# Moving step A of a signal ahead of a band split, and a spill ahead of two loads, in a fused dynamic-filter and bottleneck kernel

## The chip, the cores and the metric

The kernel runs on one core of a Trainium2 chip. The metric is the device time of one execution in microseconds (us); three executions of the kernel before took 867.71, 871.10 and 872.25 us, median 871.1.

The engines are called by these names in the profile: PE is TensorE's matmuls and PEld its weight loads, DVE is VectorE, ACT is ScalarE, POOL is GpSimd, SP is the SyncE queue that issues most of the transfers.

## The reference, cut to what matters

The input x is (4, 256, 64, 64) in float32. Layer 0 makes 49 filter weights for each pixel and applies them to the pixel's dilated 7x7 neighbourhood; layer 1 is a bottleneck of three convolutions with batch norms over the whole batch.

```python
# layer 0
k = conv(x, w1, padding 6, rhs_dilation 2) + b1          # 256 -> 128 channels, 7x7
k = conv(k, w2) + b2                                     # 128 -> 49 channels, 1x1
attn = softmax(k, axis=1)
xp = pad(x, 6)
shifts = stack([xp[:, :, 2*u:2*u+64, 2*v:2*v+64] for u in range(7) for v in range(7)], axis=1)
x = einsum('bkchw,bkhw->bchw', shifts, attn)
# layer 1
h = relu(bn(conv1x1(x, v1)));  h = relu(bn(conv3x3(h, v2)));  h = bn(conv1x1(h, v3))
out = relu(h + x)
```

## The kernel before, in words

As the dilation is 2, the picture falls into four pictures of 32 x 32 pixels per batch entry, 16 in all (`STEPS`), called images here. They are handled in 8 pairs (`PAIRS`). The kernel has one long part for layer 0, in which a convolution and an application of filters run side by side, a drain of the last images, and then layer 1. The edits are in the long part.

*The convolution of a pair.* The 7-wide filter is computed in a transformed form with seven points (TWO, ONE, MINUS, HALF1, MHALF, ZERO, INF), over two channel blocks: 14 chunks per pair (`ORDER`, `CHUNKS`). For each chunk a signal, a linear combination of shifted rows of x, is made in `whole`. VectorE makes most of them (`signal`, L1475), GpSimd those of ONE and MINUS (L762). ScalarE rounds a signal into the high half in `ring` (`sig_hi`), GpSimd subtracts to get the low half (`sig_lo`, L767), and TensorE multiplies (`conv_part`, L1074 to L1076). Signals are made four chunks ahead of the multiplication. The buffer `xbuf` is rewritten in place between signals: step A (`a_of`, L1495) on VectorE after the TWO signal of that channel block, then step B (`b_of`, L1504) on VectorE, which makes `pairs2`, then step C (`c_of`, L778) on GpSimd. VectorE adds TensorE's results into `logit` (`combine`, L1552), 17 combinations per pair. For the softmax the rows at the edges of a tile have to be carried to neighbouring partitions: the spill, two DMAs for each half of `logit`'s columns (`spill`, L596 and L597), before `softmax_top`. The weights then go to HBM in band form (`scatter`, L610).

*The application to an image.* For image g the band matrices are read from HBM in two halves (`load_raw`, L629) and x in four parts (`load_xq`, L588). TensorE transposes the bands for each of 8 tiles (`band_T`, L1144) and x (`x_T`, L1160). ScalarE rounds the high half (`bandhi`), VectorE makes the low half (`bandlo`, L1387), and TensorE multiplies in ten units (`unit`, L1074 to L1076 with `band_hi` and `xT_hi`), the last of which, unit 9, needs the bands of tile 7. `proj` (L1192) is the first 1x1 convolution of layer 1.

*The order.* Every engine works through a written-out schedule. A pair takes two halves, `half(q)` for q = 0 to 15; half q holds seven chunks of the convolution of pair q // 2, and image q - 3 (`LAG`). A half is cut into parts 0 to 14, and each engine's function names what it does in each part. Each engine executes its instructions in that order and waits by semaphores for what they need. The SP queue has the same kind of order in its own `half(q)`: a DMA whose condition does not hold yet keeps all that stand behind it waiting.

Around the change, on VectorE, an odd half ends like this: in part 13 the signal of the last slot, which is the TWO signal of channel block 1 of the next pair (L1475, two instructions); in part 14 `bandlo(image, 7)`; then step A of that signal's buffer (L1658 and L1659); then part 0 of the next half with the combination of INF. At q = 1, where there is no image yet, step A stands in part 13 already, behind that combination (L1674 to L1676). TensorE has the transpose of tile 7's bands in part 13 (L1227), and in part 14 unit 6, `proj`, and units 7, 8 and 9 (L1229 to L1232). In the next half's part 0 it has `band_T` of tile 0 of the next image, which needs `load_raw(coming, 0)`, in part 1 `x_T` of its first part, which needs `load_xq(coming, 0)`, and the second half of `raw` from part 6 on.

On SP an odd half issues: `load_xq(image, 2)`, `load_x`, `store_y`, `load_xq(image, 3)`, `load_x`, `load_xq(coming, 0)`, `load_raw(coming, 0)`, `spill(conv, 1)`, `load_xq(coming, 1)`, `load_raw(coming, 1)`. `spill(conv, 1)` waits for the combination before ZERO, which VectorE does in part 10 of the odd half. `spill(conv, 0)` is issued first in the next half (L648).

Of the kernel before, what the change touches and what calls it, by code (L numbers as in the profile page):

```python
# [32 lines left out]
PAIRS = 2 * B  # L33
# [38 lines left out]
SLOTS = CHUNKS // 2  # L72
# [28 lines left out]
def chunk_at(s, point, cb):  # L101
    return CHUNKS * s + ORDER.index((point, cb))
# [5 lines left out]
def signals(k):  # L108

    mine = chunk_of(k)[1] in BY_POOL  # L110
    return sum((chunk_of(i)[1] in BY_POOL) == mine for i in range(k + 1))
# [7 lines left out]
def build(nc, x, w1, b1, w2, b2, v1, g1, c1, v2, g2, c2, v3, g3, c3, out):  # L119
# [6 lines left out]
    with top:  # L126
# [166 lines left out]
        def schedule(q):  # L293


            conv = q // 2 if q < 2 * PAIRS else None
            first = SLOTS * q
            image = q - LAG if 0 <= q - LAG < STEPS else None
            tail = q - LAG - 1 if 0 <= q - LAG - 1 < STEPS else None
            coming = q - LAG + 1 if 0 <= q - LAG + 1 < STEPS else None  # L300
            soft = q // 2 - 1 if q % 2 == 0 and 0 <= q // 2 - 1 < PAIRS else None
            return conv, first, image, tail, coming, soft
# [23 lines left out]
        def xflat(i):  # L326
            return xbuf[:, i % XBUFS, :]
# [8 lines left out]
        def comb(s, i):  # L336
            return COMBOS * s + i + 1
# [102 lines left out]
        for q in range(2 * PAIRS):  # L440
            conv, first, image, tail, coming, soft = schedule(q)
# [86 lines left out]
        def _(sp):  # L528
# [61 lines left out]
            def spill(s, first):  # L590

                sp.wait_ge(comb_done, comb(s, C_ZERO - 1 if first == 1 else C_INF))
                if s:
                    sp.wait_ge(add_done, 2 * s)
                cols = slice(1, 3) if first == 1 else slice(0, 4, 3)
                sp.dma_start(up[0:P - 2, cols, :], logit[2:P, cols, 0:3 * KP]).then_inc(spilled, 16)  # L596
                sp.dma_start(dn[2:P, cols, :], logit[0:P - 2, cols, BANK - 3 * KP:BANK]).then_inc(spilled, 16)  # L597
# [47 lines left out]
            def half(q):  # L645
                conv, first, image, tail, coming, soft = schedule(q)
                if soft is not None:
                    spill(soft, 0)  # L648
                if image is not None:
                    load_xq(image, 2)  # L650
                if q % 2 == 1 and conv is not None:
                    load_x(2 * conv + XBUFS)
                if tail is not None:
                    store_y(tail)
                if image is not None:
                    load_xq(image, 3)
                if soft is not None:
                    scatter(soft, 0)
                last = q == 2 * PAIRS - 1
                if q % 2 == 1 and conv is not None:  # L660
                    load_x(2 * conv + 1 + XBUFS)
                if last:
                    spill(conv, 1)
                    spill(conv, 0)
                if coming is not None:
                    load_xq(coming, 0)
                    load_raw(coming, 0)
                if q % 2 == 1 and conv is not None and not last:
                    spill(conv, 1)
                if soft is not None:  # L670
                    scatter(soft, 1)
                if q == 2 * PAIRS - 1:
                    for pt in range(2):
                        load_xq(DRAIN + 1, pt)
                if coming is not None:
                    load_xq(coming, 1)
                    load_raw(coming, 1)
                if q == 2 * PAIRS - 1:
                    scatter(conv, 0)
# [705 lines left out]
        def _(dve):  # L1385
# [103 lines left out]
            def a_of(i):  # L1489

                s, cb = divmod(i, 2)
                dve.wait_ge(sig_dve, signals(chunk_at(s, TWO, cb)))
                n = 2 * (SH * XC // 2 + 2)
                flat = xflat(i)
                dve.scalar_tensor_tensor(out=flat[:, 0:n], in0=flat[:, 0:n], scalar=-2.0, in1=flat[:, 2:n + 2],  # L1495
                                         op0=ALU.mult, op1=ALU.add).then_inc(a_done, 1)
# [144 lines left out]
            def half(q):  # L1641
                conv, first, image, tail, coming, soft = schedule(q)
                combos = ({10: (C_ONE,), 12: (C_SUM, C_DIFF)} if q % 2 == 0 else
                          {0: (C_TWO, C_TWO + 1), 2: (C_TWO + 2, C_TWO + 3), 4: (C_HALF, C_HALF + 1, C_HALF + 2), 6: (C_HALF + 3,),
                           8: (C_MHALF, C_MHALF + 1), 10: (C_MHALF + 2, C_MHALF + 3), 12: (C_ZERO,)})
                for part in range(2 * SLOTS + 1):
                    if part == 0 and soft:
                        combine(soft, C_INF)
                    if part in (0, 7) and tail is not None:
                        y_out(tail, part // 7)  # L1650
                    if part == 2 * SLOTS and q == 2 * PAIRS - 1:
                        combine(conv, C_INF)
                    if image is not None:
                        for i in image_parts(q, part):
                            image_part(image, i)
                            if i in (9, 12) and q == 2 * PAIRS - 1:
                                (softmax_top if i == 9 else softmax_end)(conv)
                    if part == 2 * SLOTS and image is not None and q % 2 == 1 and conv + 1 < PAIRS:  # L1658
                        a_of(2 * conv + 3)  # L1659
                    if part == 2 and tail is not None:  # L1660
                        x_lo(tail, 1)
                    if conv is not None:
                        for i in combos.get(part, ()):
                            combine(conv, i)
                    if part == 4 and soft is not None:
                        softmax_top(soft)
                    if part == 7 and soft is not None:
                        softmax_end(soft)
                    if conv is not None and part < 2 * SLOTS:
                        if part % 2:  # L1670
                            signal_slot(first + part // 2)
                        if q % 2 == 1 and conv + 1 < PAIRS and part in (7, 9):
                            (a_of if part == 7 else b_of)(2 * conv + 2)
                        if q == 1 and part == 13:  # L1674
                            combine(conv, C_INF)
                            a_of(2 * conv + 3)  # L1676
                        if q % 2 == 0 and conv and part == 1:
                            b_of(2 * conv + 1)
# [115 lines left out]
            for a in range(2):  # L1794
                rows, cols = slice(64 * a, 64 * a + 64), slice(64 * a, 64 * a + 64)
                part = cov[rows, cols]
# [9 lines left out]
            for m in range(32):  # L1806
# [5 lines left out]
                part = x1_place(u)[:, 2 * a:2 * a + 2, h * HALF:(h + 1) * HALF]  # L1812
# [28 lines left out]
```

## Time and profile before

| | |
|---|---|
| executions, us | 867.71, 871.10, 872.25 (median 871.1) |
| the profiled execution, us | 867.71 |
| its span, first to last instruction, us | 865.9 |
| mean granted TensorE clock | 0.983 |
| PE busy | 811.0 us, 94% |
| DVE busy | 650.0 us, 75% |
| ACT busy | 375.9 us, 43% |
| POOL busy | 344.3 us, 40% |

The profile records one execution. Busy time is the time in which at least one instruction of the engine is under way. In a timeline each row gives the start, the duration, the engine, the line and the operands of an instruction, and in square brackets how long its engine sat idle before it and what ended that. Instructions of one engine overlap a little, since the next one is started before the last has written its results. A mean over the span hides the stages: the first 140 us prepare filters and fill the pipeline, the drain begins at about 605 us, layer 1 at about 690 us.

### The profile page before, as it was taken

To read this page: it belongs to the slowest core of one execution; us is meant where nothing else is said; L and a number is where in the kernel's file an instruction comes from. 1 tells how busy PE (TensorE), PEld (TensorE's weight loads), DVE (VectorE), ACT (ScalarE), POOL (GpSimd) and SP (SyncE) were. 2 spreads that over 40 slices of the span, in tenths; PEclk is the share of its full clock that TensorE was granted. 3 is DMA by queue.
4 is the path that set the end of the run, shared out by engine and by line. 5 is a ranking of instruction groups with operands and counts; after the bars stand their busy time and mean duration, and the time that the engine had idled before them with its cause. 6 is when DMAs were issued, how large, how long until landed. Compare 5 with 4: busy or idle time off the path is not lost.

```text
span 865.9 us, 13972 instructions
## 1 busy us (share of the span) xinstructions
PE 811.0 (94%) x5084; PEld 769.9 (89%) x5084; DVE 650.0 (75%) x884; ACT 375.9 (43%) x647; POOL 344.3 (40%) x256
## 2 busy tenths in 40 slices
PE   4997988999999999999999999999979889996796
PEld 4997988999999999999999999999978767775685
DVE  4895888898689589778968977896476667129796
ACT  1432112334344434435344434534256697116396
POOL 3318586385267238527723842772200010006200
PEclk9999999999999999999999999999989989999999
DMA  9920515986894996879499688757299985020598
GB/s 264 374 104 1 98 28 135 216 214 177 185 240 115 247 181 182 208 162 251 108 247 179 172 217 167 202 117 211 64 271 297 233 335 220 0 83 15 184 427 360
DMA packets 249932, 162.18 MB, mean 187 GB/s; under 512 B 191833, under 2 KB 232778, under 8 KB 247178
## 3 DMA queue, kind: packets, MB, share of 16 engines
q1 hardware_dynamic: 241162, 144.52, 63.6%
q10 hardware_dynamic: 8704, 16.78, 5.9%
q8 instruction: 42, 0.69, 0.4%
q14 instruction: 24, 0.20, 0.1%
HBM read 99.48 MB, written 56.36 MB: 180 GB/s over the span
## 4 chain that ended last, share of the span: by engine, by line
PE 78%; DVE 8%; POOL 5%; issue 4%; DMA 2%; ACT 1%; SPq 1%; DVEq 0%; ACTq 0%; POOLq 0%
PE ps L1076 21%; PE ps L1074 21%; PE ps L1075 21%; PE ps L1144 4%; PE ps L1192 4%; PE ps L1160 3%; POOL xbuf L778 2%; PE ps L1099 1%; POOL ring L767 1%; DMA w1raw<-in_L_conv_w 1%; DVE y L1777 1%; POOL whole L762 1%; DVE hT L1387 1%; DVE whole L1475 1%; DVE wsum L1427 1%
## 5 line engine op out<-in xcount | busy, mean ns | idle before, releaser
L767 POOL TENSOR_TENSOR ring<-whole,ring 128x576 fp32r<-128x576 f32 x112 | 186.4, 1669 | 274.5 <-ACT ring L848 274.5
L1074 PE MATMUL ps<-w_hi,ring 128*128 128x336 f32 x832 | 277.7, 334 | 9.5 <-DVE me L1552 7.3
L1076 PE MATMUL ps<-w_hi,ring 128*128 128x336 f32 x832 | 265.1, 319 | 0.0
L1075 PE MATMUL ps<-w_lo,ring 128*128 128x336 f32 x832 | 264.1, 317 | 0.0
L1074 PEld LDWEIGHTS ps<-w_hi,ring 128*128 128x128 f32 x832 | 159.7, 192 | 10.3 <-issue 7.8
L1075 PEld LDWEIGHTS ps<-w_lo,ring 128*128 128x128 f32 x832 | 159.6, 192 | 0.0
L1076 PEld LDWEIGHTS ps<-w_hi,ring 128*128 128x128 f32 x832 | 158.7, 191 | 0.0
L848 ACT ACTIVATE ring<-whole 128x576 fp32r<-128x576 f32 x112 | 87.4, 781 | 107.8 <-POOL whole L762 52.5
L848 ACT ACTIVATE band_hi<-ps 128x320 fp32r<-128x320 f32 (+1 forms) x128 | 53.2, 419 | 128.4 <-PE ps L1144 122.3
L1475 DVE SCALAR_TENSOR_TENSOR whole<-xbuf 128x576 f32<-128x576 f32 x80 | 84.7, 1061 | 14.6 <-POOL ring L767 7.5
L1074 PE MATMUL ps<-band_hi,xT_hi 128*128 128x224 f32 (+2 forms) x320 | 94.7, 296 | 0.0
L1075 PE MATMUL ps<-band_lo,xT_hi 128*128 128x224 f32 (+2 forms) x320 | 93.1, 291 | 0.0
L1076 PE MATMUL ps<-band_hi,xT_lo 128*128 128x224 f32 (+2 forms) x320 | 93.0, 291 | 0.0
L778 POOL TENSOR_TENSOR xbuf<-xbuf 128x1152 f32<-128x1152 f32 x32 | 86.1, 2690 | 1.3
L1387 DVE TENSOR_TENSOR band_lo<-ps,band_hi 128x320 fp32r<-128x320 f32 (+1 forms) x128 | 57.9, 456 | 24.0 <-ACT band_hi L848 23.6
L848 ACT ACTIVATE xT_hi<-ps 128x512 fp32r<-128x512 f32 x64 | 38.2, 598 | 76.5 <-PE ps L1160 76.5
L1552 DVE SCALAR_TENSOR_TENSOR logit<-ps,logit 128x480 f32<-128x480 f32 x80 | 52.2, 653 | 17.8 <-PE ps L1076 14.1
L1074 PE MATMUL ps<-h_hi,v_hi 128*128 128x512 f32 x160 | 64.5, 403 | 0.4 <-DVE x1in L1813 0.4
L1076 PE MATMUL ps<-h_hi,v_lo 128*128 128x512 f32 x160 | 64.4, 403 | 0.0
L1075 PE MATMUL ps<-h_lo,v_hi 128*128 128x512 f32 x160 | 64.2, 401 | 0.0
L1074 PEld LDWEIGHTS ps<-band_hi,xT_hi 128*128 128x128 f32 x320 | 61.5, 192 | 1.4 <-issue 0.2
L1075 PEld LDWEIGHTS ps<-band_lo,xT_hi 128*128 128x128 f32 x320 | 61.6, 192 | 1.2
(165 smaller groups left out, 1355.4 us busy)
## 6 DMA issues: line engine op xcount, KB each, us to landing
xq<-in_x SPq DMA_DIRECT2D x116, 256.0 KB, 4.8
raw<-bands SPq DMA_DIRECT2D x32, 768.0 KB, 6.9
xbuf<-in_x SPq DMA_DIRECT2D x16, 1024.0 KB, 8.7
x_dram<-x ACTq DMA_DIRECT2D x32, 512.0 KB, 5.0
x1in<-x_dram SPq DMA_DIRECT2D x7, 2048.0 KB, 13.0
bands<-wide SPq DMA_DIRECT2D x64, 199.0 KB, 5.8
out<-x1in SPq DMA_DIRECT2D x12, 1024.0 KB, 6.5
w1raw<-in_L_conv_w SPq DMA_DIRECT2D x2, 3136.0 KB, 12.7
```

The costliest lines, as they stand in the source:

```text
L767: pool.tensor_tensor(split(k, 1), positions(whole[:, k % TBUFS, :], 0, 2), split(k, 0).bitcast(F32), ALU.subtract).then_inc(sig_lo_done, 1)
L778: pool.tensor_tensor(a, b, a, ALU.subtract).then_inc(c_done, 1)
L848: return act.activation(dst, src, ACT.Copy)
L1074: pe.matmul(dst, l_hi, r_hi_, start=first, stop=False, **kw)
L1075: pe.matmul(dst, l_hi, r_lo_, start=False, stop=False, **kw)
L1076: return pe.matmul(dst, l_lo, r_hi_, start=False, stop=last, **kw)
L1144: mm = pe.transpose(bank[:, i * P:(i + 1) * P], src, ident[:, :])
L1160: mm = pe.transpose(bank[:, t * C + kb * P:t * C + (kb + 1) * P], src[:, kb, 4 * t:4 * t + 4, g % 2::2], ident[:, :])
L1192: mm = pe.matmul(bank, v1pack[:, cb, :], r[:, cb, :], start=(cb == 0 and j == 0), stop=(cb == CB - 1 and j == 1))
L1387: return dve.tensor_tensor(dst, a, b, ALU.subtract)
L1475: dve.scalar_tensor_tensor(out=dst, in0=a, scalar=factor, in1=b, op0=ALU.mult, op1=ALU.add).then_inc(done, 1)
L1552: dve.scalar_tensor_tensor(out=dst, in0=m, scalar=factor, in1=src, op0=ALU.mult, op1=ALU.add).then_inc(comb_done, 1)
```

## The change

Two orders are changed. On SP, `spill(conv, 1)` of every odd half stands ahead of `load_xq(coming, 0)` and `load_raw(coming, 0)`, not behind them; in the last half the order stays what it was. On VectorE, step A of signal `2 * conv + 3` is done in part 13 of every odd half, behind the signal, as it was at q = 1, and no longer behind `bandlo(image, 7)` in part 14. No instruction is added or taken away.

```diff
@@ SP, half(q)
                 if soft is not None:
                     scatter(soft, 0)
-                last = q == 2 * PAIRS - 1
                 if q % 2 == 1 and conv is not None:
                     load_x(2 * conv + 1 + XBUFS)
-                if last:
                     spill(conv, 1)
-                    spill(conv, 0)
+                    if q == 2 * PAIRS - 1:
+                        spill(conv, 0)
                 if coming is not None:
                     load_xq(coming, 0)
                     load_raw(coming, 0)
-                if q % 2 == 1 and conv is not None and not last:
-                    spill(conv, 1)
                 if soft is not None:
                     scatter(soft, 1)
@@ VectorE, half(q)
                             image_part(image, i)
                             if i in (9, 12) and q == 2 * PAIRS - 1:
                                 (softmax_top if i == 9 else softmax_end)(conv)
-                    if part == 2 * SLOTS and image is not None and q % 2 == 1 and conv + 1 < PAIRS:
-                        a_of(2 * conv + 3)
                     if part == 2 and tail is not None:
                         x_lo(tail, 1)
...
                         if q % 2 == 1 and conv + 1 < PAIRS and part in (7, 9):
                             (a_of if part == 7 else b_of)(2 * conv + 2)
-                        if q == 1 and part == 13:
-                            combine(conv, C_INF)
+                        if q % 2 == 1 and conv + 1 < PAIRS and part == 13:
+                            if q == 1:
+                                combine(conv, C_INF)
                             a_of(2 * conv + 3)
                         if q % 2 == 0 and conv and part == 1:
                             b_of(2 * conv + 1)
```

## Rows read from the trace of the kernel before

**Rows 1.** Busy time by stretch: stretch, sum of us, each engine (instructions), clock, DMA, GB/s.
```profile
210.00:285.00 75.00, 75.00 (x525) 74.16 (x524) 61.21 (x83) 31.82 (x61) 39.06 (x28) 1.00 0.82 192
...
510.00:585.00 75.00, 75.00 (x524) 74.16 (x524) 61.19 (x83) 31.87 (x61) 39.55 (x25) 1.00 0.74 177
```

**Rows 2.** Timeline of VectorE around step A: start us, us, engine, line, operation.
```profile
253.08 0.77 DVE L1475 SCALAR_TENSOR_TENSOR whole<-xbuf,whole 128x576 f32<-128x576 f32 x1
253.76 0.38 DVE L1387 TENSOR_TENSOR band_lo<-ps,band_hi 128x224 fp32r<-128x224 f32 x1
254.06 3.48 DVE L1495 SCALAR_TENSOR_TENSOR xbuf<-xbuf 128x2308 f32<-128x2308 f32 x1
257.46 0.65 DVE L1552 SCALAR_TENSOR_TENSOR logit<-ps,logit 128x480 f32<-128x480 f32 x1
...
554.79 3.47 DVE L1495 SCALAR_TENSOR_TENSOR xbuf<-xbuf 128x2308 f32<-128x2308 f32 x1
```

**Rows 3.** Timeline of TensorE: unit 9's first matmul, and the next band transpose.
```profile
256.16 0.27 PE L1074 MATMUL ps<-band_hi,xT_hi 128*128 128x224 f32 x1
...
256.82 0.38 PE L1144 MATMUL ps<-ident,raw 128*128 128x128 f32 x2
```

**Rows 4.** Timeline of VectorE where GpSimd runs beside it, and the line of step A.
```profile
101.81 1.84 DVE L1475 SCALAR_TENSOR_TENSOR whole<-xbuf,whole 128x576 f32<-128x576 f32 x1
...
238.30 0.76 DVE L1475 SCALAR_TENSOR_TENSOR whole<-xbuf,whole 128x576 f32<-128x576 f32 x1
239.09 2.56 DVE L1495 SCALAR_TENSOR_TENSOR xbuf<-xbuf 128x2308 f32<-128x2308 f32 x1
...
L1495 DVE SCALAR_TENSOR_TENSOR xbuf<-xbuf x16: 2561/2566/3483, 19.4 to 554.8; 128x2308 f32<-128x2308 f32 x16
```

**Rows 5.** Timeline of GpSimd at the same times.
```profile
101.44 1.61 POOL L767 TENSOR_TENSOR ring<-whole,ring 128x576 fp32r<-128x576 f32 x1 [4.62 <-ACT ring L848]
...
240.29 2.65 POOL L767 TENSOR_TENSOR ring<-whole,ring 128x576 fp32r<-128x576 f32 x1 [3.64 <-ACT ring L848]
...
253.31 1.81 POOL L767 TENSOR_TENSOR ring<-whole,ring 128x576 fp32r<-128x576 f32 x1 [0.88 <-ACT ring L848]
255.08 6.62 POOL L778 TENSOR_TENSOR xbuf<-xbuf 128x1152 f32<-128x1152 f32 x2
```

**Rows 6.** Timelines of VectorE and TensorE at a wait in the drain.
```profile
607.31 0.68 DVE L1387 TENSOR_TENSOR xT_lo<-ps,xT_hi 128x512 fp32r<-128x512 f32 x1
...
608.05 0.50 PE L1192 MATMUL ps<-x_hi,v1pack 128*128 128x512 f32 x1 [1.02 <-DVE xT_lo L1387]
608.38 0.40 PE L1192 MATMUL ps<-x_lo,v1pack 128*128 128x512 f32 x1
```

**Rows 7.** Timeline of the SP queue: start and duration of the issue, not of the transfer.
```profile
223.75 1.31 SPq L588 DMA_DIRECT2D xq<-in_x  x2
...
239.14 0.67 SPq L538 DMA_DIRECT2D xbuf<-in_x  x1
242.30 3.71 SPq L588 DMA_DIRECT2D xq<-in_x  x2
246.10 1.08 SPq L629 DMA_DIRECT2D raw<-bands  x1
247.28 0.94 SPq L596 DMA_DIRECT2D up<-logit  x1
248.28 0.85 SPq L597 DMA_DIRECT2D dn<-logit  x1
```

**Rows 8.** Timeline of VectorE: the combinations for which `spill(conv, 1)` waits.
```profile
245.56 1.41 DVE L1552 SCALAR_TENSOR_TENSOR logit<-ps,logit 128x480 f32<-128x480 f32 x2
```

**Rows 9.** The issues of line 629, all 32: us from issue to landing.
```profile
DMA to landing us min/median/max: 4.8/6.9/9.3
```

**Rows 10.** Busy time by stretch again, columns as in rows 1.
```profile
122.00:132.00 10.00, 7.80 (x41) 7.52 (x40) 7.98 (x6) 1.90 (x4) 8.25 (x6) 0.83 0.01 2
793.00:797.00 4.00, 2.55 (x19) 2.14 (x20) 3.97 (x5) 2.41 (x4) 2.64 (x2) 1.00 0.00 0
```

## The prediction

> **What bounds the kernel now.** I read the busy time by stretch first. In two stretches of 75.00 us, one near the start and one near the end of the part that the change touches, the matmul engine is busy 75.00 of 75.00 us at a granted clock of 1.00, the vector engine 61.2, GpSimd 39 [rows 1]. The reader is to see a TensorE that waits for nothing: nothing inside this part can get faster by making another engine earlier, and every microsecond that TensorE is made to wait there is added to the end. Then I read the timelines of the engines around the edits. The part repeats with a period of 75.18 us (254.06 to 554.79 is four periods [rows 2]), so one instance, at 251 to 260 us, stands for all.
>
> Which halves are touched: the odd halves q = 3, 5, 7, 9, 11, 13, six of them (254.06 is q = 5 and 554.79 is q = 13 [rows 2]; q = 3 lies one period before the first). At q = 1 no image is there, so both edits leave the order as it was; at q = 15 there is no next pair for step A, and the SP order is the same in both versions.
>
> **Edit 1, the vector engine: step A of signal 2·conv+3 goes ahead of bandlo(image, 7).** Nothing is added or removed; two neighbours change places. Before: the second TWO signal runs 253.08 to 253.85, bandlo(7) 253.76 to 254.14, A 254.06 to 257.54, the next combine from 257.46 [rows 2]. TensorE consumes the result of bandlo(7) in the last unit of the half, at 256.16 [rows 3]; so bandlo(7) has 256.16 - 254.14 = 2.0 us of slack. A takes 3.48 us here. That is more than the slack, whatever hides the rest.
>
> When does A end in its new place? It starts as soon as the second TWO signal has ended; in the pair at 238.30 the step follows 0.79 us after the signal's start, so here at 253.08 + 0.79 = 253.87. Its length alone is 2.56 [rows 4], but in its old place it is 3.48, and beside it GpSimd has sig_lo from 253.31 to 255.12 and then step C [rows 5]. A's stretched end is 255.12 + 2.42; so A moved by about 0.14 us before sig_lo's end and ran at its own speed after it. Starting 0.19 earlier then gains nothing: it would end at 257.54 again with a length of 3.67. The same order of events is seen at 101.44: GpSimd's sig_lo begins there, and the signal that the vector engine starts 0.37 us later, at 101.81, takes 1.84 instead of the 0.76 of its kind and ends with GpSimd [rows 4, 5]. The opposite order is seen at 240.29, where A had begun first, at 239.09: A keeps its 2.56 and GpSimd's operation takes 2.65 [rows 4, 5].
>
> So bandlo(7) starts at 257.46 (the start of what follows A now), takes 0.39 and ends at 257.85. It has a PSUM and an SBUF input; the combine at 257.46, of the same kind, takes its usual 0.65 although step C is in progress [rows 2], so I add nothing for GpSimd. A released matmul starts 0.06 us after the vector instruction's end (607.31 + 0.68 = 607.99 to 608.05), and the first matmul after a wait takes 0.50 against 0.40 of the next, 0.10 more [rows 6]. The last unit starts at 257.91 instead of 256.16: 1.75 + 0.10 = 1.85 us per half. Times six: 11.1 us. The bounds: if A took its recorded 3.48 from its new start, 0.19 less each, 1.66 and 10.0 in all; if bandlo(7) were stretched as a signal beside GpSimd was (1.84 against 0.76, 1.1 more), 2.9 and 17.6; if A got ahead of sig_lo, it is the third rival below. I take 11.1, as the row at 101.81 is the nearest case: sig_lo already started, and a vector instruction with two SBUF inputs behind it.
>
> The Trainium skill, "SBUF — State Buffer", section "Who interferes with whom", says that a vector instruction with two SBUF inputs and a GpSimd instruction that reads SBUF exclude each other for the whole instruction, and that the one issued first wins. By that rule the length of A can't be taken along to its new place; its end is set by sig_lo's end, and the sum is 11.1; by the recorded length alone it would be 10.0. The rows at 101.44 and 240.29 agree with the rule (1.84 and 2.65).
>
> Is the wait given back later? The conv, transpose and unit matmuls behind it are all in TensorE's order and TensorE is full until the end of this part, so no. The other engines get 1.85 us more slack in each pair. What is late next is what follows the last unit: the band transpose of the next image, at 256.82, now 258.67.
>
> **Edit 2, the SP queue: spill(conv, 1) goes ahead of load_xq(coming, 0) and load_raw(coming, 0).** Nothing is added, but SP now stands at the wait of the spill before it issues the loads. Before: two xq from 242.30 (3.71), raw from 246.10 (1.08), the two spill DMAs 247.28 to 249.13 [rows 7]. The spill waits for the combine that ends at 245.56 + 1.41 = 246.97 [rows 8]. After: spill 247.0 to 248.9, then the two xq, which take between 1.31 (a quiet queue, at 223.75) and 3.71 [rows 7]. The queue will be quiet, since SP issues nothing from 239.8 to 247.0, where before it had 512 KB of xq and 768 KB of raw under way; I take 1.4, so raw is issued at 250.3, bound 252.7. A raw load lands 4.8 to 9.3 us after its issue, median 6.9 [rows 9]: 257.2, between 255.1 and 262.0. TensorE wants it in the band transpose at 256.82 [rows 3], which edit 1 has moved to 258.67. So at the median it has 1.5 us to spare, and the cost is nothing; that cover is edit 1's own wait, and alone this edit would cost up to 0.4 per half at the median. At the far end (262.0) it is 3.3 per half. The other direction: the spill data is wanted by softmax_top only in the next half behind spill(soft, 0), which is issued after the last combine, so bringing this spill forward gains nothing. load_raw(coming, 1) is issued later too, but is needed only from the fourth band transpose on, in part 6 of the 15 of the next half, and a half is 37.6 us, so some 14 us on. Value taken: 0.
>
> **Sum.** 11.1 + 0 = 11.1 us (1.3%). The profiled execution took 867.7 us (span 865.9), so it would take 878.8. It was the fastest of the three; their median is 871.1 and their mean 870.4. I forecast the median of the changed kernel as 870.4 + 11.1 = 881.5; 882.2 would follow from the median.
>
> **The rivals.**
> 1. *The raw load comes late as well.* Speaks for it: SP gives away 4.2 us of lead (246.10 to 250.3), and landings spread over 4.5 us [rows 9]. Against: the queue is empty when it is issued. With an issue at 252.7 and the median landing, 259.6, 0.9 per half; with the latest landing 3.3. Between 5 and 20 us more, around 887 to 901; I put 888 on it.
> 2. *The wait pulls the matmul clock down.* In the 10 us from 122 TensorE is busy 7.80, so it idled 2.2, and the granted clock is 0.83 on average, between its levels of 2.4 and 1.2 GHz: 1.7 us lost [rows 10]. Against: from 793 to 797 TensorE is busy 2.55 of 4.00 us, idle for 1.45, and stays at 1.00 [rows 10]. Ours is nearer to that (its idle reads as about 1.6, as the last matmul before it still runs). If all six fell: 6 x 1.7 = 10 more, 892.
> 3. *A gets ahead of sig_lo.* If A began at 253.87 ahead of GpSimd's operation, it would keep its 2.56, end at 256.43, bandlo(7) at 256.74, the matmul at 256.80: 0.64 + 0.10 = 0.74 per half, 4.5 in all: 874.9. Speaks for it: the case at 239.09. Against: sig_lo is recorded as started at 253.31, before A can start.
> 4. *Not slower.* bandlo(7) is there in time only if it ends by 256.1, so A would have to be over by 255.8, within 1.9 us of 253.87; the shortest of the 16 is 2.56 [rows 4]. Or bandlo(7) has a slack of 3.8 us instead of 2.0; nothing ahead of it on the vector engine is changed. Price 0: 870 to 871. Faster could only come from outside the six periods, where nothing is changed.
>
> **Chances.** Forecast 0.63; rival 1 0.16; rival 2 0.04; rival 3 0.09; not slower 0.06; faster 0.02. Range 875 to 890: it takes in rival 3 and the near part of rival 1; the forecast's own range is 879 to 885 (10.0 to 12.5 on 870.4, and the spread of the runs, 867.7 to 872.3). A measurement tells about 0.5% (4.4 us) from no change. Slower by over 0.5%: forecast, rivals 1 and 2, and half of rival 3, which lies on the bound, 0.87; faster 0.02; same 0.11.
>
> **What would show it.** In the trace after: A before bandlo(7) with a length of about 3.6 (2.56 would be rival 3); a wait of TensorE of about 1.6 us on band_lo, six times, near the end of each odd half; TensorE's busy time per period the same, the period 77.0 instead of 75.2; a granted clock of 1.00 there (if not, rival 2); no wait of TensorE for a DMA into raw (if there is, rival 1); the spill issued at the combine's end with the loads behind it. The forecast is wrong if TensorE stays without a wait at the last unit.

## The result and the profile after

The changed kernel takes 883.5 us (median of 4 runs, 879.4 to 887.1), the kernel before 869.9 in the same series (4 runs, 867.71 to 872.25): a ratio of 1.016, with a 95% interval of 1.0126 to 1.0194. It is 13.6 us slower by the medians. The profiled execution took 884.8 us, against 867.7 of before.

The page of the changed kernel: span, busy time of each engine, the granted clock in 40 slices, and the group of the unit matmuls with its idle time.

```profile
span 883.0 us, 13972 instructions
...
PE 817.7 (93%) x5084; PEld 774.4 (88%) x5084; DVE 644.8 (73%) x884; ACT 376.7 (43%) x647; POOL 337.4 (38%) x256
...
PEclk9998998999999999999999999999989889998999
...
L1071 PE MATMUL ps<-band_hi,xT_hi 128*128 128x224 f32 (+2 forms) x320 | 96.0, 300 | 9.4 <-DVE band_lo L1384 9.3
```

The last row is what the change made: in front of the unit matmuls TensorE now sits idle for 9.4 us, and 9.3 of these end when `band_lo` is done. (Lines lie 3 to 4 lower in the changed kernel: L1071 is L1074 of before, L1384 is L1387, L1492 is L1495, L1141 is L1144.)

Now the stretches. The columns are those of [rows 1]; the first two rows are shifted copies of its stretches, each 3 us longer, the third is the filling of the pipeline, the last the drain.

```profile
214.00:292.00 78.00, 76.46 (x534) 75.36 (x533) 61.23 (x84) 33.15 (x63) 38.25 (x28) 1.00 0.80 187
520.00:598.00 78.00, 76.46 (x536) 75.37 (x534) 61.17 (x83) 32.16 (x60) 38.20 (x26) 1.00 0.73 173
80.00:150.00 70.00, 60.06 (x344) 59.41 (x344) 57.19 (x51) 13.71 (x19) 47.95 (x34) 0.88 0.32 72
614.00:717.00 103.00, 87.68 (x575) 81.95 (x574) 63.62 (x121) 50.63 (x107) 10.29 (x14) 0.91 0.76 205
```

TensorE was busy for 75.00 of 75.00 us in [rows 1]; here it misses 1.54 of 78.00, in each of the two stretches, at a clock of 1.00. The third and fourth rows are for later; the same stretches of the kernel before read:

```profile
80.00:150.00 70.00, 60.50 (x361) 59.72 (x360) 58.29 (x51) 13.75 (x19) 48.57 (x34) 0.93 0.33 77
600.00:700.00 100.00, 85.99 (x579) 80.64 (x578) 64.39 (x123) 51.39 (x109) 10.79 (x15) 0.94 0.78 211
```

The timeline of the changed kernel at the instance that [rows 2, 3, 5, 7] show, first VectorE and GpSimd:

```profile
257.23 0.76 DVE L1472 SCALAR_TENSOR_TENSOR whole<-xbuf,whole 128x576 f32<-128x576 f32 x1
257.48 1.78 POOL L764 TENSOR_TENSOR ring<-whole,ring 128x576 fp32r<-128x576 f32 x1 [0.90 <-ACT ring L845]
258.02 3.65 DVE L1492 SCALAR_TENSOR_TENSOR xbuf<-xbuf 128x2308 f32<-128x2308 f32 x1
...
261.60 0.38 DVE L1384 TENSOR_TENSOR band_lo<-ps,band_hi 128x224 fp32r<-128x224 f32 x1
261.90 0.64 DVE L1549 SCALAR_TENSOR_TENSOR logit<-ps,logit 128x480 f32<-128x480 f32 x1
...
262.03 0.37 PE L1071 MATMUL ps<-band_hi,xT_hi 128*128 128x224 f32 x1 [1.54 <-DVE band_lo L1384]
...
262.80 0.38 PE L1141 MATMUL ps<-ident,raw 128*128 128x128 f32 x2
```

Read it from the bottom up. Unit 9 starts at 262.03 after 1.54 us of idle time, 0.05 behind the end of `bandlo(7)` (261.60 + 0.38 = 261.98). That instruction waited in line behind step A, which took 3.65 us and ended 2.4 us behind GpSimd's `sig_lo` (257.48 + 1.78 = 259.26; 258.02 + 3.65 = 261.67). `sig_lo` itself had been held before that: it takes 1.41 us alone (e6 below), and here it ends 1.27 us behind the end of the TWO signal (257.23 + 0.76 = 257.99), beside which it started. So the two engines went one after the other: signal, `sig_lo`, step A.

And the SP queue at the same place:

```profile
251.16 0.93 SPq L596 DMA_DIRECT2D up<-logit  x1
252.13 0.85 SPq L597 DMA_DIRECT2D dn<-logit  x1
253.03 1.31 SPq L588 DMA_DIRECT2D xq<-in_x  x2
254.44 2.69 SPq L629 DMA_DIRECT2D raw<-bands  x1
257.18 1.51 SPq L588 DMA_DIRECT2D xq<-in_x  x2
258.79 3.91 SPq L629 DMA_DIRECT2D raw<-bands  x1
262.80 0.86 SPq L596 DMA_DIRECT2D up<-logit  x1
```

The spill comes first, then the two `xq`, then `raw` at 254.44. It landed 7.4 us later, at 261.8, and the band transpose that reads it started at 262.80. The last row, the next half's spill, is issued right at the end of a 3.91 us long issue of the second `raw`. That row looks unimportant, and e7 below shows that it is not.

### The profile page after: what moved, and what is told of

It reads as the page before. It is cut to its first block, busy times and chain, and to the rows that moved or that the text cites. A ratio compares the mean times of both kernels' runs of the same rounds, so it can differ in the third digit from the quotient of the medians.

```text
span 883.0 us, 13972 instructions
## 1 busy us (share of the span) xinstructions
PE 817.7 (93%) x5084; PEld 774.4 (88%) x5084; DVE 644.8 (73%) x884; ACT 376.7 (43%) x647; POOL 337.4 (38%) x256
## 4 chain that ended last, share of the span: by engine, by line
PE 65%; DVE 10%; issue 8%; DMA 5%; POOL 4%; ACT 4%; SPq 3%; ACTq 0%; DVEq 0%; POOLq 0%
PE ps L1071 18%; PE ps L1073 18%; PE ps L1072 18%; PE ps L1141 4%; PE ps L1157 2%; POOL xbuf L775 2%; PE ps L1189 2%; DVE whole L1472 2%; DMA raw<-bands 2%; DMA bands<-wide 2%; PE ps L1096 1%; POOL ring L764 1%; DMA w1raw<-in_L_conv_w 1%; DVE logit L1549 1%; DVE y L1773 1%
## 5 line engine op out<-in xcount | busy, mean ns | idle before, releaser
L764 POOL TENSOR_TENSOR ring<-whole,ring 128x576 fp32r<-128x576 f32 x112 | 179.2, 1603 | 295.0 <-ACT ring L845 295.0
L1071 PE MATMUL ps<-w_hi,ring 128*128 128x336 f32 x832 | 278.7, 335 | 9.9 <-DVE me L1549 7.7
L1071 PEld LDWEIGHTS ps<-w_hi,ring 128*128 128x128 f32 x832 | 160.7, 193 | 10.7 <-issue 8.2
L1071 PE MATMUL ps<-band_hi,xT_hi 128*128 128x224 f32 (+2 forms) x320 | 96.0, 300 | 9.4 <-DVE band_lo L1384 9.3
L1472 DVE SCALAR_TENSOR_TENSOR whole<-xbuf 128x576 f32<-128x576 f32 x80 | 82.1, 1029 | 14.6 <-POOL ring L764 7.5
L1384 DVE TENSOR_TENSOR band_lo<-ps,band_hi 128x320 fp32r<-128x320 f32 (+1 forms) x128 | 58.1, 457 | 34.3 <-ACT band_hi L845 33.9
L1071 PEld LDWEIGHTS ps<-band_hi,xT_hi 128*128 128x128 f32 x320 | 62.0, 194 | 12.3 <-DVE band_lo L1384 10.9
L1071 PE MATMUL ps<-h_hi,v_hi 128*128 128x512 f32 x160 | 64.7, 404 | 0.8 <-DVE x1in L1809 0.4
L1384 DVE TENSOR_TENSOR xT_lo<-ps,xT_hi 128x512 fp32r<-128x512 f32 x64 | 43.8, 686 | 28.3 <-ACT xT_hi L845 28.2
```

Source lines behind the costliest of these rows:

```text
L764: pool.tensor_tensor(split(k, 1), positions(whole[:, k % TBUFS, :], 0, 2), split(k, 0).bitcast(F32), ALU.subtract).then_inc(sig_lo_done, 1)
L1071: pe.matmul(dst, l_hi, r_hi_, start=first, stop=False, **kw)
L1384: return dve.tensor_tensor(dst, a, b, ALU.subtract)
L1472: dve.scalar_tensor_tensor(out=dst, in0=a, scalar=factor, in1=b, op0=ALU.mult, op1=ALU.add).then_inc(done, 1)
```

## Where the 17 us of the traced execution are

The spans of the two traced executions differ by 17.1 us, the medians by 13.6. The band transpose at 256.82 in [rows 3] is the one at 262.80 here: 5.98 us later, after two of the six changed halves. The period of the part is 77.02 instead of 75.18, so each half added 1.84 to 1.85, and 5.98 - 2 x 1.85 = 2.3 us were there before the first changed half. So:

| | us |
|---|---|
| filling, up to 178 us: granted clock 0.88 instead of 0.93 between 80 and 150 | 2.3 |
| six halves, 1.85 each | 11.1 |
| one late `raw` (0.2 of idle time in the third of the six halves) | 0.4 |
| drain and layer 1, the rest of 17.1 | 3.3 |

In the drain the two rows above show 1.3 us more idle time (103.00 - 87.68 = 15.3 against 14.0) and a granted clock of 0.91 instead of 0.94 over nearly the same work. The waits of the whole run there, first the changed kernel's (engine, line, waited for, us in total, times, longest), then those of before:

```profile
PE ps L1157 <- DVE y L1614: 2.5, 1, 2.5
ACT y L845 <- DMA y_dram<-y: 4.7, 1, 4.7
PE ps L1141 <- DMA raw<-bands: 0.2, 1, 0.2
```

```profile
PE ps L1160 <- DVE y L1617: 1.1, 1, 1.1
ACT y L848 <- DMA y_dram<-y: 3.4, 1, 3.4
```

ScalarE waits 1.3 us longer for a store of y; it holds VectorE, which holds TensorE. The filling phase contains nothing that was changed; its difference is one of executions: `e11` below, whose filling is that of before, has the same 0.88 there and is 2.7 us late at that point. Another traced execution of the changed kernel (below, `e3`) had a mean clock of 0.983, as before has, and a span of 880.4, 14.5 over that of before.

The longer wait in the drain is less clear. TensorE's wait for y at this place is 1.1 us in before, 1.2 in e8 and 2.3 in e9 (experiments below), whose long parts are alike. It is 2.2 to 3.8 in e6, the changed kernel, e3, e2 and e1, but 0.4 in e10, whose long part is slower as well. Whether the edits lengthen it stays open.

## The experiments

Twelve runs were made in four series, each beside the kernel before on the same chip; e3 is the changed kernel again, e10 and e12 are e7 again. Microseconds of a ratio are worked out as (ratio - 1) times the median of before in that series.

### First series: one edit at a time (before: 870.58, 17 runs)

**e1, edit 1 alone.** Step A in part 13, the SP order as before.

```diff
-                    if part == 2 * SLOTS and image is not None and q % 2 == 1 and conv + 1 < PAIRS:
-                        a_of(2 * conv + 3)
...
+                        if q % 2 == 1 and conv + 1 < PAIRS and part == 13:
...
                             a_of(2 * conv + 3)
```

> The kernel before with the vector engine's edit alone (step A ahead of bandlo(7)); the SP order is the old one. Theory: the whole price is this edit's, six waits of TensorE of about 1.6 us (1.85 us each with the shift of the first matmul), so +11 us, ratio about 1.013, and A at 3.65 us. Rival (the wait is only moved from the queue edit to this one, both are needed): less than +5 us.

Measured: 882.71 us, ratio 1.0132 (1.0109 to 1.0156), +11.5. Its waits between 150 and 600 us hold one row of TensorE's matmuls:

```profile
PE ps L1074 <- DVE band_lo L1387: 9.3, 6, 1.6
```

Period 77.00, step A 3.65. The 11.1 of the sum stands, in place and in size.

**e2, edit 2 alone.** The spill ahead of the two loads, VectorE as before.

```diff
-                if last:
                     spill(conv, 1)
...
                     load_raw(coming, 0)
-                if q % 2 == 1 and conv is not None and not last:
-                    spill(conv, 1)
```

> The kernel before with the SP edit alone (spill ahead of the two loads); the vector order is the old one. What I predicted: up to 0.4 us per half, 0 to +2.4 us. What the trace after now says: raw was issued 4.2 us later and landed 7.2 to 8.8 us after its issue, so 0.8 to 2.2 us after TensorE's old time for the band transpose; by that +5 to +13 us, with six waits of TensorE on the DMA into raw and none on band_lo. The two are told apart by the time and by the row of waits.

Measured: 881.25 us, ratio 1.012 (1.0094 to 1.0146), +10.4. My term for it alone was up to 0.4 per half at the median landing, 2.4 in all. Its waits between 150 and 600:

```profile
PEld ps L1141 <- DMA raw<-bands: 9.3, 6, 2.1
PE ps L1141 <- DMA raw<-bands: 5.9, 4, 2.0
DVE logit L1558 <- DMA dn<-logit: 3.1, 4, 1.0
PE ps L1141 <- DVE logit L1549: 2.3, 2, 1.2
```

and the instance at 250 us on SP and TensorE:

```profile
247.73 0.93 SPq L596 DMA_DIRECT2D up<-logit  x1
249.60 1.30 SPq L588 DMA_DIRECT2D xq<-in_x  x2
251.01 2.67 SPq L629 DMA_DIRECT2D raw<-bands  x1
...
258.41 0.44 PE L1141 MATMUL ps<-ident,raw 128*128 128x128 f32 x2 [0.70 <-DMA raw<-bands]
```

The weight loads and the matmuls of the band transpose wait for `raw` in all six halves (the two that are put down to VectorE's `logit` are the same instruction in the other two halves, and the weight load beside it waits for the DMA). The six landings took 6.7, 7.4, 8.7, 7.8, 8.3 and 7.3 us, a median of 7.6, and the periods were 76.55, 76.11, 77.37, 76.53 and 77.03: 1.5 us over 75.18 in the mean. The third row, VectorE waiting for the spill, had been in no sum of mine.

**e3, both edits: the changed kernel once more.**

> The changed kernel once more, beside the two halves of it. If the two waits cover each other (the late raw load hides under the wait for band_lo), both together cost about as much as the vector edit alone, within 2 us: +11 to +14. If they add, both are the sum of the two single ones, +16 to +24.

Measured: 883.66 us, ratio 1.015 (1.0125 to 1.0175), +13.1. The wait on `band_lo` is 9.3 in six as in e1, and `raw` is late once, by 0.2. So 11.5 and 10.4 alone make 13.1 together, not 21.9: the wait of edit 1 and that of edit 2 stand within 1 us of each other in TensorE's order, and the first covers the second. What e3 has over e1, 1.6 by the ratios and 1.0 by the medians, lies inside the intervals of both.

**e4, edit 1 with its wait made harmless.** Unit 9 of the six images is done behind the first piece of the next half's convolution, so that `bandlo(7)` may be late.

```diff
-                    for i in (7, 8, 9):
+                    for i in (7, 8) if moved(image) else (7, 8, 9):
                         unit(image, i)
...
                         conv_part(first + part // 2, part % 2)
+                    if part == 0 and moved(tail):
+                        unit(tail, 9)
```

> The vector edit alone, and TensorE does unit 9 of the image of the six odd halves one conv part later (behind part 0 of the next half, about 1.9 us). Nothing is added or left out. Theory (the price is only that unit 9 stands 1.75 us ahead of the new end of bandlo(7)): no wait on band_lo is left and the time is that of the kernel before, within 1 us. Rival (the price comes from the vector engine's later work, such as the next combination, or from GpSimd): it stays at +8 us or more.

Measured: 872.17 us, ratio 1.0015 (0.9998 to 1.0032), +1.3. TensorE waits for no other engine and for no DMA between 150 and 600 us, and the period is 75.33, though step A still takes 3.65. So nearly all of edit 1's price comes by the one wait of unit 9; 0.15 us per period, 0.9 in six, stay.

### Second series: what each price is made of (before: 871.94, 17 runs)

**e5, both edits with unit 9 late.** The cover over the `raw` load is taken off, as in e4 on the changed kernel.

> Both edits, and unit 9 of the six odd halves' images one conv part later on TensorE, as in the run with the vector edit alone. That takes the wait for band_lo away, under which the late raw load was hidden. Theory (each edit has a wait of its own, and in the changed kernel they lie over each other): the price of the queue edit comes out, +9 to +14 us, six waits of TensorE on the DMA into raw of 1.5 to 2.5 us, as the band transpose now stands 0.66 us earlier, and none on band_lo. Rival (the raw load is late only where TensorE was late too): within 2 us of the kernel before.

Measured: 886.96 us, ratio 1.0184 (1.0156 to 1.0212), +16.0, more than I expected:

```profile
PE ps L1141 <- DMA raw<-bands: 10.1, 6, 2.4
```

With the wait of unit 9 gone, the load is late in all six halves. The periods run from 76.49 to 78.97, 2.2 over 75.18 in the mean, 0.7 more than in e2. Unit 9 takes 0.66 (256.16 to 256.82 in [rows 3]) and no longer stands ahead of the transpose that needs the load; that fits, but is only argued. The edit that was nearly free under cover is not free without it: mending edit 1 alone in this way gained nothing (+16.0 here, +13.1 in e3).

**e6, edit 1 with GpSimd held back.** `sig_lo` of that chunk waits for step A, so that A goes first.

```diff
+                if k % CHUNKS == 2 and k > CHUNKS:
+                    pool.wait_ge(a_done, 2 * (k // CHUNKS) + 2)
                 pool.wait_ge(sig_hi_done, k + 1)
```

> The vector edit alone, and GpSimd's sig_lo of chunk 2 waits for step A, so that A is first. Nothing is left out. Theory (whichever of the two starts first runs at its own speed and the other stands still; A's end was set by sig_lo's end): A takes 2.56 instead of 3.65 us, the wait of TensorE is 0.5 instead of 1.6 us, and the price falls from 11.5 to about 4.5 us (0.74 per half). Rival (A is slow there for another reason, such as the transfers into xbuf): A stays at 3.5 us and the price at 11.

```profile
256.34 2.57 DVE L1497 SCALAR_TENSOR_TENSOR xbuf<-xbuf 128x2308 f32<-128x2308 f32 x1
258.98 1.41 POOL L769 TENSOR_TENSOR ring<-whole,ring 128x576 fp32r<-128x576 f32 x1 [4.09 <-DVE xbuf L1497]
...
259.26 0.37 PE L1076 MATMUL ps<-band_hi,xT_hi 128*128 128x224 f32 x1 [0.46 <-DVE band_lo L1389]
```

Step A takes 2.57 instead of 3.65, `sig_lo` 1.41 instead of 1.78, and the wait of unit 9 falls from 1.54 to 0.46. The period is 75.92, 0.74 over 75.18: what the third rival said for this case. Measured: 878.62 us, ratio 1.0079 (1.0062 to 1.0096), +6.9. Six times 0.74 is 4.4; the other 2.5 us are not in these periods. The traced execution shows two places outside them: it is 1.7 us late before the first changed half, at a clock of 0.90 between 80 and 150 us (the edit also holds GpSimd once at q = 1, so this may not be the clock alone), and TensorE's wait for y in the drain is 2.2 instead of 1.1. How much of the 2.5 is the edit's stays open.

**e7, edit 2 with the `raw` load directly behind the spill**, ahead of the two `xq`. If a late `raw` is all that edit 2 costs, nothing should be left.

```diff
                     spill(conv, 1)
...
+                    if early:
+                        load_raw(coming, 0)
                     load_xq(coming, 0)
-                    load_raw(coming, 0)
+                    if not early:
+                        load_raw(coming, 0)
```

> The SP edit alone, but in the six odd halves the raw load is issued ahead of the two xq loads, right behind the spill. Theory (the raw load is late because the two xq, 2048 pieces of 256 B, stand ahead of it in the same queue, not because SP waits for the combination): raw is issued at about 249.0 instead of 250.3 and lands 5.5 us later at 254.5, ahead of the band transpose at 256.8, the xq land before the x transpose at 258.9, and the time is that of the kernel before within 1.5 us. Rival (the spill's wait alone makes it late): raw lands after 256.8 and +4 us or more stay, or the xq take its place with a wait of the x transpose.

Measured: 883.49 us (4 runs, 876.96 to 885.24), ratio 1.0145 (1.012 to 1.017), +12.6. One half of the theory held: `raw`, issued at 249.11 and landed 6.4 us later, was in time, as in every half. The other fell: the kernel was as slow. The waits between 150 and 600 of the execution that took 876.96:

```profile
DVE logit L1562 <- DMA dn<-logit: 4.8, 6, 1.4
PE ps L1145 <- DVE band_lo L1388: 4.6, 2, 2.3
```

and one of the two places where it hurts:

```profile
416.68 1.42 POOL L768 TENSOR_TENSOR ring<-whole,ring 128x576 fp32r<-128x576 f32 x1 [0.87 <-ACT ring L849]
416.76 1.95 DVE L1562 SCALAR_TENSOR_TENSOR logit<-up,edge,logit 128x576 f32<-128x576 f32 x1 [1.15 <-DMA dn<-logit]
418.06 1.66 POOL L763 TENSOR_TENSOR whole<-pairs 128x576 f32<-128x576 f32 x1
418.75 1.59 DVE L1562 SCALAR_TENSOR_TENSOR logit<-dn,edge,logit 128x576 f32<-128x576 f32 x1
...
424.26 0.52 PE L1145 MATMUL ps<-ident,raw 128*128 128x128 f32 x3 [2.28 <-DVE band_lo L1388]
```

Two periods are 78.04 and 78.00 us long, 2.85 over 75.18, the others are at most 0.2 longer than before. What is late is the next half's `spill(soft, 0)`: it stands in the queue behind the loads that the edit pushed back, and the softmax waits 1.15 us for its rows. That alone VectorE could bear. But its two additions then start beside GpSimd's work and take 1.95 and 1.59 us, where the kernel before has 0.88 and 0.82 in an instance that is not disturbed; the lost time reaches `bandlo`, and through it TensorE. In the four other halves of this trace only the second addition is stretched (1.85 to 1.93), and TensorE doesn't wait. The same division holds in the traces of e10 and e12: TensorE waits 2.3 us in just those halves in which the first addition, too, is stretched, to between 1.07 and 1.95 where it takes 0.82 in the others.

The Trainium skill, "SBUF — State Buffer", section "Who interferes with whom", gives the reason why the additions stretch: a vector instruction with two SBUF inputs and a GpSimd instruction that reads SBUF shut each other out for their whole length. The rows agree with it in e6 (step A 2.57 and then `sig_lo` 1.41, where step A behind `sig_lo` took 3.65), and here: GpSimd's instruction of 416.68 takes 1.42 and ends at 418.10, the first addition ends 0.61 behind it, at 418.71; GpSimd's next takes 1.66 and ends at 419.72, the second addition ends 0.62 behind it, at 420.34. That the wait of TensorE goes when GpSimd's work is moved away from the additions is still an inference: no run did that.

**e8, the kernel before with a store earlier.** For the wait on y in the drain: `store_y` of image 12 ahead of `load_v`.

```diff
+            store_y(DRAIN - 1)
             load_v()
-            store_y(DRAIN - 1)
             store_y(DRAIN)
```

> The kernel before with one other change, in the drain: SP issues the store of y1 of image 12 ahead of the loads of v2 and v3, 3.2 us earlier. In the trace of before the scalar engine waits 3.4 us for that store (4.7 in the trace of after), and TensorE 1.1 us behind it (2.5 after). Theory: this wait goes, -1 to -3 us, more where the matmul clock had fallen behind it. Rival (something else is late next, such as the vector engine): no difference.

Measured: 869.9 us, ratio 0.9983 (0.9968 to 0.9998). SP still stood at the two `raw` loads in front until 665 us and issued the store at 666.49, instead of 667.80 in the kernel before; ScalarE waited 3.4 us all the same, and TensorE 1.2. So the wait didn't go. The 1.5 us by which the ratio is faster, with an interval that nearly reaches no change, are explained by no row.

### Third series (before: 870.96, 15 runs)

**e9, e7 and the second `raw` load behind the next half's spill.** The spill no longer stands behind 768 KB.

```diff
                     spill(soft, 0)
+                if q % 2 == 0 and q > LAG:
+                    load_raw(image, 1)
                 if image is not None:
                     load_xq(image, 2)
...
                     load_xq(coming, 1)
-                    load_raw(coming, 1)
+                    if not early:
+                        load_raw(coming, 1)
```

> The run with raw first, and in the six odd halves load_raw(coming, 1) is no longer issued ahead of the next half's spill(soft, 0) but behind it. The traces with the queue edit show the vector engine waiting for that second spill (0.4 to 1.4 us, six times in the run with raw first) and TensorE 2.3 us behind it in two halves. Theory (the queue edit has a second price: the loads that it delays stand in front of the next spill): the vector engine's wait for dn goes, TensorE has no wait left in this part, and the time is that of the kernel before within 2 us, against +11.6 in the run with raw first. Rival (the second spill is late for the xq, or something else is): +6 us or more stay.

```profile
258.23 0.86 SPq L596 DMA_DIRECT2D up<-logit  x1
260.07 1.01 SPq L629 DMA_DIRECT2D raw<-bands  x1
...
265.12 0.88 DVE L1565 SCALAR_TENSOR_TENSOR logit<-up,edge,logit 128x576 f32<-128x576 f32 x1
```

Measured: 872.41 us, ratio 1.0017 (1.0004 to 1.0031), +1.5. Neither TensorE nor VectorE waits for a DMA between 150 and 600 us, the addition starts without a wait and takes 0.88, and all periods are 75.17 to 75.19. With that both prices of edit 2 are found: a late `raw`, and behind it a late second spill. The edit is all but free only if both loads are put where they disturb nothing, and even then it gains nothing: the spill had slack before. The 1.5 us that stay (0.3 to 2.7 by the interval) are in none of the periods.

**e10, e7 once more**, one execution.

> The run with raw first once more, for a second trace. Its first trace is of its fastest execution (877.0 against a median of 883.5) and had the wait of 2.3 us in two halves of six. Theory (each of the six halves has this wait or not, by how the second spill lands, 2.85 us of period each): this execution has it in three to five halves, and its time is 869.5 + 2.85 for each plus 1 or 2. Rival: two halves again at a time of 883, and the rest is spent elsewhere.

Measured: 875.76 us, again with two long periods (78.04 and 78.01), VectorE's wait on `dn` 7.0 us in six. The expected number of halves, three to five, was wrong; the time fits two steps (869.5 + 5.7 = 875.2).

**e11, the kernel before with the store earlier still**: ahead of the two `raw` loads as well.

```diff
+            store_y(DRAIN - 1)
             for h in range(2):
                 load_raw(DRAIN + 2, h)
             load_v()
-            store_y(DRAIN - 1)
```

> The kernel before, with the store of y1 of image 12 ahead of the two raw loads of image 14 as well, for which SP waits until the bands have landed. In the run with the store ahead of the v loads alone it was issued only 1.3 us earlier (666.5), as SP stood at those raw loads until 665.1, and the scalar engine waited as long (3.4 us). Theory: issued at about 658.5 it lands by 664, the scalar engine's wait of 3.4 and TensorE's of 1.1 go, and the kernel is 1 to 3 us faster than before (ratio 0.997 to 0.999). Rival: no difference.

```profile
660.87 1.06 SPq L638 DMA_DIRECT2D y_dram<-y  x1
```

Measured: 867.04 us (6 runs, 865.12 to 867.94), ratio 0.9952 (0.9939 to 0.9966), 4.2 us faster than before. The store is issued 6.9 us earlier than the 667.80 of the kernel before, and 9.6 us earlier against the work around it, as this execution was 2.7 us late from its filling phase on. Both waits, ScalarE's on `y_dram` and TensorE's on y, are gone. The gain is more than the 1 to 3 us expected, and more than TensorE's wait of 1.1; the rest is not explained. This version beats the kernel before and the changed one; it has neither of the two edits.

### Fourth series (before: 872.0, 9 runs)

**e12, e7 timed once more**, since its executions lay 8 us apart.

> The run with raw first, timed once more. Its two traces are of executions of 877.0 and 875.8 us with the wait in two halves of six; its three other executions took 882.3 to 885.2. Theory (a half has the wait of 2.3 us or not, by how the second spill lands): the executions lie in steps of about 2.9 us above 870, some near 876 and some near 882 to 885. Rival (the two traces show all of it and the slower executions were an accident of that series): the median is 876 within 1.5 us.

Measured: 886.35 us (5 runs, 882.66 to 889.18), ratio 1.0166 (1.0141 to 1.0191). The traced execution, 882.66, has three disturbed halves:

```profile
PE ps L1145 <- DVE band_lo L1388: 6.9, 3, 2.3
DVE logit L1562 <- DMA dn<-logit: 6.4, 6, 1.6
```

The rival fell, as no execution lay near 876. The three traces fit steps of about 2.85: two disturbed halves at 875.76 and 876.96, three at 882.66. Three steps of 2.85 over 872.0 make 880.6; the other 2 us can be those of this trace's filling phase, 2.4 us late at a clock of 0.88. The slower executions would need four halves or more, up to all six for 889.18; none of them was traced, so the steps are shown for two and three halves only.

## Why the prediction was right, and where it was not

The forecast was 881.5 us, the measured median 883.5, inside the forecast's own range of 879 to 885. Its main mechanism is what happened. By its steps:

- *Edit 1: confirmed.* Step A 3.67 said, 3.65 found; end set by `sig_lo`'s end plus 2.42 said, plus 2.41 found; idle time about 1.6 said, 1.54 found; period 77.03 said, 77.02 found; six halves. The bound of 10.0 (the recorded 3.48 taken along) and that of 17.6 (a stretched `bandlo`, 0.38 found) didn't come. e1 times it alone at +11.5 beside 11.1, e4 shows that unit 9's wait carries all but about 1 us of it. One reading behind it was off: the signal at 101.81 doesn't end with GpSimd's operation (101.44 + 1.61 = 103.05) but 0.60 behind it, at 103.65. That is the same pattern as step A's 2.42 behind `sig_lo`, so the sum stands.
- *The third rival's price: confirmed.* Its condition, A ahead of `sig_lo`, was not met in the changed kernel; e6 made it true and the period grew by the 0.74 that the rival named. The whole run grew by more, 6.9 instead of 4.5.
- *The second rival (clock): not in the part.* The granted clock stays at 1.00 through waits of 1.54.
- *Edit 2, the issue: confirmed.* `raw` at 250.3 said; this trace is late there by the 2.3 of the filling phase and one changed half of 1.85: 254.45, and 254.44 was found.
- *Edit 2, the landing: missed.* The step was "The queue will be quiet" and "alone this edit would cost up to 0.4 per half at the median". I took the median of all 32 landings [rows 9], 6.9, which mixes three kinds: in the kernel before the first load of an even half takes 4.8 to 5.5, that of an odd half 6.1 to 8.2, and the second load of a half 6.6 to 9.3 (those between 170 and 600 us). In e2 the landings were 6.7 to 8.7, median 7.6, late in every half, and the issue took 2.7 us in four of the six, where it took 1.08 before; the two `xq` ahead of it were issued in the 1.3 us of a quiet queue, as said. The median of its own kind in the kernel before, 7.05, would have given 250.3 + 7.05 - 256.82 = 0.5 and 0.1 for the start, 0.6 per half; that of e2, 1.1 and 0.1, 1.2 per half; 1.5 were measured, and 10.4 in all, not 0.4 and 2.4. What makes the landing slow is not shown. It is not the two `xq` directly ahead alone: they stand there in the kernel before as well, and in e7, with `raw` ahead of them, it landed after 5.7 to 7.6, median 7.15; e7 was in time mainly because it issued `raw` 1.2 us earlier. The rest of the 10.4 over six times 1.5 is open. The miss did not reach the total only because the late load lay under edit 1's wait. That cover was foreseen, its size was not: the margin that I gave as 1.5 us was 0.1 to 1.0, once 0.2 short. A landing 1 us slower would have added to the total in every half but one or two, so it is in part luck that the term of 0 came out right.
- *Edit 2, what stands behind: missed.* I followed the moved DMA and the two that it passed, and wrote of `load_raw(coming, 1)` that its being late does no harm. True of its own reader; but `spill(soft, 0)` of the next half stands behind it in the same queue, and its data is wanted at once. e7 shows the price (2.3 us of TensorE's time in each disturbed half), e9 shows that moving that load takes it away. In the changed kernel VectorE waited for that spill once, for 0.4 us, and TensorE not at all for it.
- *The first rival (raw late as well)* was thus the truer picture of edit 2, but not of the changed kernel: there it came once in six.
- *The total.* 11.1 was said and 13.6 measured, 13.1 in e3. The six halves hold 11.1 to 11.5 of it. What is over, 2 us, is outside the changed part in the traces (the filling phase, which no edit touches, and the drain). Whether some of it belongs to the edits, through the wait for y in the drain, is open, and so is edit 2's part: e3 over e1 is 1.0 to 1.6 with intervals of 2 us each way.

## What to carry to other kernels

Beside an engine that never waits, compare two numbers before moving an instruction in front of another: the slack between the passed one's end and its reader's start (2.0 us here), and the length of the moved one as it will be in the new place, beside whatever runs there (3.65, not the 2.56 of its kind). In a queue that works in order, the price of moving a transfer is not that of the passed ones alone but of everything that stands behind them until the queue has caught up, here a spill one half later. And prices of edits don't add when their waits stand in the same spot: 11.5 and 10.4 made 13.1, so each has to be timed alone before one of them is called free.

## What the runs showed of the hardware

A `raw` load of 768 KB, the same transfer each time, took 0.37 us to issue and 4.8 to 5.5 to land in the even halves of the kernel before, and 6.1 to 8.2 to land in the odd halves. In the odd halves of e2 it took 6.7 to 8.7, with two `xq` loads directly ahead of it, and in those of e7 5.7 to 7.6, without them. The same transfer thus landed after anything from 4.8 to 8.7 us in different places, and one median for all of them misleads.

A vector instruction with two SBUF inputs and a GpSimd one on SBUF took turns instead of sharing. Step A and `sig_lo` took 2.57 and 1.41 one after the other in e6. Where `sig_lo` had started first, step A took 3.65 and ended 2.41 behind it, and `sig_lo` ended 1.27 behind the signal that had started ahead of it. The band split, with one input in PSUM and one in SBUF, took its 0.38 beside GpSimd's step C.

Waits of TensorE of 1.5 us left the granted clock at 1.00 in all six places. In the filling phase, in which nothing was changed, the clock differed between executions: 0.93 between 80 and 150 us in before, 0.88 in the changed kernel and in e11, which were 2.3 and 2.7 us late at its end.
